# Message sums laid down turned, and a node update without transposes

**Profile.** One profiled execution on the slowest core, in us unless ns is written; L12 is line 12 of the kernel. 1 busy time (PEld: TensorE's weight loads), 2 busy tenths in 40 slices (PEclk: granted clock), 3 DMA queues, 4 the chain that ended last, 5 costly groups with the idle time before them and its releaser, 6 DMA issues. The chain is left out here.

```text
span 3239.8 us, 59015 instructions
## 1 busy us (share of the span) xinstructions
PE 2768.2 (85%) x11769; PEld 1624.1 (50%) x11823; DVE 2259.6 (70%) x7510; ACT 1864.4 (58%) x4415; POOL 2004.5 (62%) x1957
## 2 busy tenths in 40 slices
PE   1997999999999999798888888888897954999997
PEld 0885555555655555333333333333333853565664
DVE  3897777777777776598888889889895963223222
ACT  6785555555555555477777777777774232222222
POOL 4564777777777777577777777777773325233222
PEclk9998999999999999899999999999999655999998
DMA  7642333333333333465656566566666142122210
GB/s 190 240 163 102 130 124 129 126 127 125 125 129 125 129 127 123 144 199 192 198 188 194 189 203 199 188 196 198 203 200 108 57 161 95 56 62 93 78 63 9
DMA packets 238289, 460.59 MB, mean 142 GB/s; under 512 B 53014, under 2 KB 152874, under 8 KB 237976
## 3 DMA queue, kind: packets, MB, share of 16 engines
q0 software_dynamic: 88240, 239.90, 22.8%
q1 hardware_dynamic: 148390, 219.08, 21.2%
q10 hardware_dynamic: 1600, 0.92, 0.1%
HBM read 291.03 MB, written 175.44 MB: 144 GB/s over the span
## 5 line engine op out<-in xcount | busy, mean ns | idle before, releaser
L1172 PE MATMUL s_pO<-s_msg,s_eq 128*128 128x512 f32 x1664 | 903.1, 625 | 159.3 <-DVE s_msg L1143 122.3
L1049 POOL DMA_INDIRECT s_y<-ysctab,s_w x832 | 874.0, 1051 | 266.1 <-issue 238.6
L785 POOL DMA_INDIRECT rec<-e_rec,e_place x784 | 758.6, 968 | 264.7 <-issue 206.1
L1094 ACT COPY sums<-s_pO x832 | 481.7, 579 | 285.6 <-PE s_pO L1172 268.5
L1172 PEld LDWEIGHTS s_pO<-s_msg,s_eq 128*128 128x128 f32 x1664 | 293.3, 193 | 555.0 <-issue 541.5
L1133 DVE TENSOR_TENSOR s_ev<-s_y,s_w 128x384 f32<-128x384 f32 x416 | 229.1, 551 | 155.4 <-DMA s_y<-ysctab,s_w 142.7
L950 PE MATMUL e_pW<-e_fc,e_h 64*128 64x256 f32 x1568 | 299.1, 461 | 2.5 <-DVE e_rec L879 2.3
L1168 PE MATMUL s_pO<-s_zero_b 128*128 128x512 bf16 x780 | 300.3, 385 | 0.0
L1075 ACT ACTIVATE s_eq<-iota,s_w 128x128 f32<-128x128 f32 x832 | 288.1, 396 | 10.0 <-DMA s_w<-rec 10.0
L878 DVE TENSOR_SCALAR e_rec<-e_pW,e_shb 128x128 f32<-128x128 f32 x392 | 135.8, 346 | 212.8 <-PE e_pW L950 211.8
L2091 PE MATMUL x_pH<-x_xT,x_w 128*128 128x489 f32 (+1 forms) x512 | 221.5, 592 | 19.4 <-ACT x_hid L1995 18.4
(11 more groups left out here) (303 smaller groups left out, 4986.0 us busy)
## 6 DMA issues: line engine op xcount, KB each, us to landing
s_w<-rec SPq DMA_DIRECT2D x208, 528.0 KB
s_y<-ysctab,s_w POOLq DMA_INDIRECT x832
ysctab<-n_ysc SPq DMA_DIRECT2D x49, 256.0 KB, 2.1
rec<-e_rec,e_place POOLq DMA_INDIRECT x784
buf<-e_zeros SPq DMA_DIRECT2D x48, 172.0 KB
x_w<-in_L_ffn_w SPq DMA_DIRECT2D x16, 512.0 KB, 5.1
x_w<-in_L_ffn_w SPq DMA_DIRECT2D x8, 1024.0 KB, 7.3
x_xb<-buf SPq DMA_DIRECT2D x8, 952.0 KB
```

The lines of the kernel that those rows point to most:

```text
L785: pool.indirect_dma_start(k.rec, bass.IndirectOffsetOnAxis(ap=place[:, j, g:g + 1], axis=0), rec[:, j, g, :], None).then_inc(sent[j].sem, 16)
L1049: pool.indirect_dma_start(y[:, s_, :], None, k.ytab, bass.IndirectOffsetOnAxis(ap=w[:, c_, q, D + 1:D + 2].bitcast(I32), axis=0)).then_inc ...
L1094: nc.scalar.copy(k.sums[:, bass.ds(to, CNT)], pO[:, bass.ds(at, CNT)]).then_inc(kept.sem, 1)
L1172: nc.tensor.matmul(pO[:, bass.ds(at[q], CNT)], eq[:, m % 4, g % 2, :], msg[:, m % 4, g % 2, 0:8, :].rearrange("p a c -> p (a c)"), start=F ...
```

**Starting point.**

| | before |
|---|---|
| median of 3 runs | 3227.85 us (3225.88 to 3306.01) |
| the profiled execution's own time | 3241.59 us |
| its span | 3239.8 us, mean granted TensorE clock 0.932 |
| busy share: PE, PEld, DVE | 85%, 50%, 70% |
| busy share: ACT, POOL | 58%, 62% |

**Reference program.**

```python
m0a = wA * es * sh0
m0b = wD * jnp.einsum('eud,ed->eu', ev, sh1) * INV_SQRT3
m1a = wB[:, :, None] * es[:, :, None] * sh1[:, None, :]
m1b = wC[:, :, None] * ev * sh0[:, :, None]
mid_s = jnp.concatenate([m0a, m0b], axis=1)              # 128 values
mid_v = jnp.concatenate([m1a, m1b], axis=1)              # 3 x 128 values
ns = jax.ops.segment_sum(mid_s, src, num_segments=N)
nv = jax.ops.segment_sum(mid_v, src, num_segments=N)
ns = ns * dn[:, None]                                    # dn: degree ** -0.5
nv = nv * dn[:, None, None]
os_ = ns @ w2_s * inv2 + sc_s
ov = jnp.einsum('nud,uv->nvd', nv, w2_v) * inv2 + sc_v
os_ = os_ * jax.lax.rsqrt(jnp.mean(os_ * os_, axis=1, keepdims=True) + EPS) * g_s
rms_v = jax.lax.rsqrt(jnp.mean(ov * ov, axis=(1, 2))[:, None, None] + EPS)
ov = ov * rms_v * g_v[None, :, None]
```

**Change tried.** In the sums, each tile's one product, with the indicator as stationary side and 512 message columns moving, becomes four: each has 128 message columns as stationary side and the 128 columns of the indicator moving. The bank then holds values by node rather than nodes by value. The node update takes `sums` as stationary side as they lie: the transposes and the copies of ScalarE are gone, as are the two reductions of VectorE, whose squares and sums are now two activations per tile on ScalarE.

```diff
@@ stage_sums, TensorE
-    nc.tensor.matmul(pO[:, bass.ds(at[q], CNT)], eq[:, m % 4, g % 2, :],
-                     msg[:, m % 4, g % 2, 0:8, :].rearrange("p a c -> p (a c)"),
-                     start=False, stop=True, skip_group_check=True).then_inc(summed.sem, 1)
+    for a in range(4):
+        add = nc.tensor.matmul(pO[:, bass.ds(at[q] + a * P, P)], msg[:, m % 4, g % 2, 2 * a:2 * a + 2, :].rearrange("p b u -> p (b u)"),
+                               eq[:, m % 4, g % 2, :], start=False, stop=True, skip_group_check=True)
+    add.then_inc(summed.sem, 1)
@@ stage_gnn, VectorE, body
-    if 0 < u <= T:
-        v = u - 1
-        wait(dve, with_sc, q * T + v)
-        for h, (a, b) in enumerate(((0, MUL), (MUL, D))):
-            m = nc.vector.tensor_tensor_reduce(out=junk[:, v, a:b], in0=o[:, j, v, a:b], in1=o[:, j, v, a:b], scale=1.0 / (b - a),
-                                               scalar=0.0, op0=ALU.mult, op1=ALU.add, accum_out=ms[:, h, v:v + 1])
-        if u == T:
-            m.then_inc(squares.sem, 1)
@@ stage_gnn, ScalarE, body
+    act.wait_ge(eps_in.sem, eps_in.of(q - 1))
     for u in range(T):
-        n, p = q * T + u, (u + j) % 2
-        wait(act, turned, n)
-        act.wait_ge(through.sem, through.of(n - 2))
-        nc.scalar.copy(nT[:, p].rearrange("p a b -> p (a b)"), pT[p][:, :]).then_inc(turned_ready.sem, 1)
+        wait(act, with_sc, q * T + u)
+        for h, (a, b) in enumerate(((0, MUL), (MUL, D))):
+            m = nc.scalar.activation(junk[:, u, a:b], o[:, j, u, a:b], ACT.Square, scale=(b - a) ** -0.5, accum_out=ms[:, h, u:u + 1])
         if u == 2 and not (isinstance(q, int) and q == 0):
             root_squares(q - 1)
+    m.then_inc(squares.sem, 1)
@@ stage_gnn, TensorE (turn_, with its four transposes, and product are replaced)
     def body(q, j, turn):
-        for u in range(T + 1):
-            if u < T:
-                turn_(q, j, u)
-            if u > 0:
-                product(q, j, u - 1)
+        for u in range(T):
+            n, p = q * T + u, (u + j) % 2
+            pe.wait_ge(with_sc.sem, with_sc.of(n - 2))
+            for ch in range(4):
+                m = nc.tensor.matmul(pG[p][:, ch * MUL:(ch + 1) * MUL], k.sums[:, n * CNT + ch * P:n * CNT + (ch + 1) * P],
+                                     w2[:, min(ch, 1), :], start=True, stop=True)
+            m.then_inc(through.sem, 1)
```

More of the change, by code:

```diff
@@ L1392, in stage_gnn @@
         root, dn = sb("root", [P, NT]), sb("dn", [P, NT])
-        nT = sb("nT", [P, 2, 4, P])
         w2r, w2 = sb("w2r", [P, 2, MUL]), sb("w2", [P, 2, MUL])
@@ L1398, in stage_gnn @@
         ms, mse, rms, inv = sb("ms", [P, 2, T]), sb("mse", [P, 2, T]), sb("rms", [P, 2, T]), sb("inv", [P, 2, T])
-        pT, pG = [bank("pT0"), bank("pT1")], [bank("pG0"), bank("pG1")]
+        pG = [bank("pG0"), bank("pG1")]
         w_in, ready, degree, rooted = sem("w_in"), sem("ready"), sem("degree"), sem("rooted")
@@ L1404, in stage_gnn @@
         s = lambda name: Signal(sem(name), lead=T + 1)
-        turned, turned_ready, through, with_sc = (s(x) for x in ("turned", "turned_ready", "through", "with_sc"))
+        through, with_sc = (s(x) for x in ("through", "with_sc"))
         s = lambda name: Signal(sem(name), lead=LEAD)
@@ L1447, in _ @@
             def _(dve):
-                for x in (with_sc, squares, eps_in, inv_ready, gained):
+                for x in (with_sc, eps_in, inv_ready, gained):
                     x.credit(dve)
@@ L1535, in _ @@
             def _(act):
-                for x in (turned_ready, rms_ready):
+                for x in (squares, rms_ready):
                     x.credit(act)
@@ L1564, in _ @@
             def _(pe):
-                for x in (turned, through):
-                    x.credit(pe)
+                through.credit(pe)
                 pe.wait_ge(ready, 1)
[L1569 to L1582, removed]
-                def body(q, j, turn):
-                    for u in range(T + 1):
-                        if u < T:
-                            turn_(q, j, u)
-                        if u > 0:
-                            product(q, j, u - 1)
+                def body(q, j, turn):
+                    for u in range(T):
[5 more added lines that the diff above has]
+                        m.then_inc(through.sem, 1)
                 for q in range(NG):
```

**Outcome.** The kernel needs nearly the same time, 0.42% less.

The changed kernel takes 3226.33 us as the median of 21 runs, beside 3238.93 us for the kernel before in as many. The ratio is 0.9958 (95% interval 0.9944 to 0.9972): 13.6 us faster, 9 to 18 us by the interval. Runs in a slow state, 3287.76, 3291.82 and 10401.86 us of the changed kernel, do not count in the ratio, and the two medians as they stand differ by 12.6 us. The forecast was 28 us less than the 3227.85 us known then, or 0.86%. The time lies in the range, but the gain is about half of the one forecast.

The account below looks back on a forecast made before the run. The prediction took GpSimd's gathers to bound the sums stage and VectorE to lead the node update. From the 3227.85 us known then, -32 us in the node update and +5 in the sums gave about 3,200 us, range 3,170 to 3,240.

Parts of the forecast that it names:

- about 5 us lost in the sums stage: Sums stage: 0 to 15 us of loss expected from thinner slack and more register work, entered as 5 us.
- VectorE led there ... I take 32 us net: Node update: VectorE leads and loses two reductions, 38.2 us; some gain goes back, leaving 32 us net.
- the gathers on GpSimd set the pace in the sums stage: Sums stage: GpSimd's gathers and their issue make a tile cost 1.36 us whatever TensorE does below that.
- a half with its own weights costs about 0.11 us: Sums stage: weight loads hide under the stream; eight halves cost 0.9 to 1.02 us, under the 1.36 a tile.
- the slower case of 1.75 us a tile: Sums stage: loads not overlapping or computed addresses holding TensorE's queue add some 325 us, giving 3,550; slower by over 2%: 0.12.
- the root of a group's squares now waits behind three tiles: Node update: the previous group's root waits behind three tiles of squares, giving back some of VectorE's gain.

**Why the prediction was right in direction and wrong in size.**

The prediction said 28 us less, from two terms: 32 us gained in the node update and about 5 us lost in the sums stage. The measured gain is 13.6 us (ratio 0.9958, interval 0.9944 to 0.9972).

**The main cause.** TensorE runs the changed node update at half its clock (granted 0.50 in every stretch of it, the 1.2 GHz level) and sets the pace there. A half matmul with its own weights (a float32 matmul stands in the trace as two) costs up to 0.216 us (184 of them without a gap in 39.78 us), a tile of eight 1.71 us. In the first three of seven groups TensorE is busy nearly all the time. In the others VectorE, where it has all of its work, does a group of seven tiles in 12.4 us when TensorE's work is small (sums in bf16), and TensorE needs 13.4 here with the waits between groups. The change took a third of TensorE's matmul instructions out of the stage (588 to 392), but its mean clock there went from 0.65 to 0.50, so that its busy time only fell from 98.14 to 85.33 us. What had let the clock rise for a time in the kernel before is not shown. The node update went from 124.3 to 109.0 us, 15.3 us instead of the 32 forecast. Holding the sums in bf16, which takes TensorE's busy time in the stage from 85.33 to 19.13 us and leaves the other engines' work as it is, brought it to 92.9 us and the kernel to 0.9893 of the time before.

**The step that failed** is "VectorE led there ... I take 32 us net". The price was read from VectorE alone: 38.2 us of reductions taken off, a little given back. Neither half of the step held. VectorE did not lead by much: until the tail TensorE was busy 98.14 of 105.4 us and VectorE 89.61, and VectorE waited 14.7 us for TensorE, 10.0 of them in the first two groups, TensorE 6.1 us for VectorE. And the 38.2 us, a sum of durations that overlap, were 30.2 us of VectorE's busy time, worth 9.4 us of the stage. That the run with bf16 sums comes to 31.4 us, close to 32, does not bear the price out: 11.8 of them lie in the first two groups (27.8 us before, 16.0 then), where TensorE and not VectorE had set the pace. What was left out is the question who leads next. The answer was in the profile before. The strip showed TensorE's clock at 6 and 5 tenths in slices 32 and 33 (2511 to 2673 us), and the node update, 2493 to 2617 us, ends in slice 33. The same stage had eight halves of this shape in 1.60 us at 0.50 (from 2498.06 us) and in 0.84 us at 1.00 (from 2504.41 us). At the first price 49 tiles are 78 us of TensorE, beside the 70 us (108.16 - 38.2) left to VectorE, whose tail, 18.9 us before, comes when TensorE is done.

**How the change's parts shared the gain.** With the squares put back on VectorE the node update took 118.4 us: taken off last, the squares were worth 9.4 us, of 30.2 us less busy time on VectorE, and the transposes with their copies 5.9 us. Both are differences of single profiles.

**The clock as such.** Products of zeros on TensorE, 16 in the wait ahead of the stage and 22 a group behind the tiles, held the granted clock at 0.99 to 1.00, and the node update got shorter by added work: 101.8 us, the kernel 0.9912 of the time before. The last four groups took 49.5 us instead of 53.5, the same as with bf16. With one product behind each tile the clock was at 1.00 for two groups, fell to 0.50 after TensorE had waited 2.71 us in the third, and the stage took 106.3 us. In the changed kernel itself TensorE had been idle 7.73 us ahead of the stage and began it at 0.50. The Trainium skill, "TensorE: Matmul & The Clock Gate", Part 1, says that the throttled clock is the default and that activity releases it. The stage's start agrees. But 39.78 us of halves without a gap did not bring the clock back here, while the same halves with products of zeros between them kept it once it was up. The measurement decides: a TensorE that the trace shows busy without a gap can be at the lower clock.

**What held.** That the gathers on GpSimd set the pace in the sums stage: with four times as many TensorE instructions their idle time stayed the same (266.1 us before, 264.7 after, 23.4 of it waiting for messages), and the stage was as long as the gathers made it. That a half with its own weights costs about 0.11 us there and so hides below that pace: measured 0.111 us, eight in 0.89 us, so the slower case of 1.75 us a tile did not come. The loss allowed for this stage, 0 to 15 us and 5 in the sum, can have been 6 us at most: the timed gain less the node update's leaves -6 to +3 us. That the root of a group's squares now waits behind three tiles on ScalarE: VectorE stood 5.5 us for it in the whole stage, 0.3 us before; this is in the 12.4 us a group either way.

**What to carry to other kernels.**

When work is taken off the engine that leads a stage, price the stage again with the engine that will lead next, at the clock that it is granted in this very stage and not at the clock of the stage where its durations were read. Take the gain from the difference between the two leaders, not from the busy time removed: here 30 us of busy time were worth 9. Removing work from TensorE left it at a lower clock here (0.65 to 0.50 in the mean of the stage), so compare the granted clock of the stage in both kernels before trusting a matmul's duration.

**What the runs showed of the hardware that was not expected.**

- More work made a stage faster: 16 products of zeros on TensorE ahead of the node update and 22 a group in it took it from 109.0 to 101.8 us, with the granted clock at 0.99 to 1.00 instead of 0.50.
- A float32 half matmul with its own 128x128 weights cost 0.111 us with 128 moving columns and 0.105 us with 64 at the full clock (eight in 0.84 us), and 0.216 us with 64 at half of it. So between 64 and 128 it is not the moving columns that set the spacing. The Trainium skill, "TensorE: Matmul & The Clock Gate", section "LDWEIGHTS (loading the stationary operand)", says that a load's time goes by the columns of the stationary side, which agrees with these two spacings.
- The same gathers took 1030 to 1087 ns in the mean from one profiled execution to another, which moved the sums stage between 1120.5 and 1167.1 us. Two profiles of one kernel can differ by more than this change is worth, so the stages have to be compared one by one.
